# Cross-attention and feed-forward on eight cores: value projections made in the first units, third and fourth key products later

**Profiler page.** The page is one execution under the profiler, slowest core; times in us unless marked ns, Lnnn a source line. Parts: engine busy times, 40 slices in busy tenths (PEclk is TensorE's granted clock), DMA queues, the critical chain, the costliest instruction groups (busy, mean ns, idle before and its releaser), DMA issues.

```text
span 355.5 us, 5982 instructions; the slowest of 8 cores (352.4 to 355.5 us)
## 1 busy us (share of the span) xinstructions
PE 338.2 (95%) x1931; PEld 292.8 (82%) x1931; DVE 266.2 (75%) x713; ACT 183.2 (52%) x509; POOL 128.4 (36%) x160
## 2 busy tenths in 40 slices
PE   5869999999999999999999999999999999999996
PEld 5758887778888777878668999899898998999874
DVE  3978789998979995468878669396585775856746
ACT  2847999999987898256734032222331333221120
POOL 9147977777764666046500400300302003000000
PEclk9889999999999999999999999999999999999999
DMA  6992707300003012106001000304004021020006
GB/s 147 256 281 68 167 14 242 114 2 0 3 1 123 1 42 78 59 1 185 2 0 29 32 2 4 119 0 124 0 2 121 2 78 44 2 64 2 0 2 236
DMA packets 14703, 23.56 MB, mean 66 GB/s; under 512 B 3568, under 2 KB 5872, under 8 KB 14192
## 3 DMA queue, kind: packets, MB, share of 16 engines
q1 hardware_dynamic: 14672, 23.17, 21.9%
HBM read 20.28 MB, written 2.10 MB: 63 GB/s over the span
## 4 chain that ended last, share of the span: by engine, by line
PE 74%; DVE 11%; DMA 4%; ACT 4%; POOL 3%; issue 2%; SPq 2%; DVEq 0%; POOLq 0%; ACTq 0%
PE banks L897 23%; PE banks L735 22%; PE banks L664 15%; DVE probs L1508 4%; DMA wk_raw<-Wk 4%; PE banks L892 3%; PE banks L577 2%; PE banks L757 2%; PE banks L587 2%; DVE pT L1338 2%; ACT probs L1127 1%; PE banks L707 1%; SPq L494 1%; DVE xrow L1686 1%; POOL wk L1845 1%
## 5 line engine op out<-in xcount | busy, mean ns | idle before, releaser
L897 PEld LDWEIGHTS banks<-w2s,hid 128*128 128x128 f32 x576 | 76.4, 189 | 2.6
L897 PE MATMUL banks<-w2s,hid 128*128 128x270 f32 x576 | 77.7, 289 | 0.0
L1228 ACT ACTIVATE hid<-hid_raw 128x512 fp32r<-128x512 f32 x32 | 20.2, 633 | 93.9 <-DVE hid_raw L1568 93.9
L1952 POOL TENSOR_TENSOR w_raw<-w_raw 128x256 f32<-128x256 f32 x28 | 24.2, 865 | 116.0 <-DMA w_raw<-Wf 114.3
L1686 DVE TENSOR_TENSOR xrow<-banks,xrow 128x540 f32<-128x540 f32 (+1 forms) x64 | 45.0, 709 | 19.1 <-PE banks L897 18.4
L1127 ACT ACTIVATE probs<-probs,neg_top 128x154 f32<-128x154 f32 x128 | 52.5, 418 | 3.1 <-DVE neg_top L1508 3.0
L735 PE MATMUL banks<-xops,w1s 128*128 128x512 f32 x210 | 53.0, 393 | 0.0
L735 PEld LDWEIGHTS banks<-xops,w1s 128*128 128x128 f32 x210 | 38.3, 188 | 7.7 <-DVE hid_raw L1568 0.5
L1508 DVE CUSTOM_DVE_ANT_0 probs<-banks,bias,rstd 128x154 f32<-128x154 f32 x128 | 40.6, 373 | 4.4 <-PE banks L577 2.9
L1906 POOL TENSOR_TENSOR normed<-probs,inv_total 128x512 f32<-128x512 f32 x32 | 33.4, 1043 | 21.9 <-DVE inv_total L1517 21.7
L577 PE MATMUL banks<-keys,qT 128*128 128x308 f32 x128 | 27.6, 326 | 4.5 <-DVE qT L1338 2.7
(11 more groups left out here) (155 smaller groups left out, 603.7 us busy)
## 6 DMA issues: line engine op xcount, KB each, us to landing
w_raw<-Wf SPq DMA_DIRECT2D x16, 512.0 KB, 4.1
out<-xrow SPq DMA_DIRECT2D x8, 256.0 KB, 2.2
wq_raw<-Wq SPq DMA_DIRECT2D x4, 256.0 KB, 12.2
wk_raw<-Wk SPq DMA_DIRECT2D x4, 256.0 KB, 11.5
xT_raw<-xT SPq DMA_DIRECT2D x4, 256.0 KB, 8.1
xrow<-x SPq DMA_DIRECT2D x4, 256.0 KB, 12.3
wv_raw<-Wv SPq DMA_DIRECT2D x1, 1024.0 KB, 15.6
xT_raw<-xT SPq DMA_DIRECT2D x1, 1024.0 KB, 5.9
```

The lines of the kernel that those rows point to most:

```text
L897: done = pe.matmul(y_place(p, t, s)[:, half, 0:DZ // 2], rows, w2(p, i, b)[:, cols], start=(i == 0 and m == 0), stop=(i == 1 and m == 2))
L1952: nc.gpsimd.tensor_tensor(own[:, to, :], own[:, one, :], own[:, two_, :], op).then_inc(w1_sums, 1)
```

**Starting point.**

- time, median of 3 runs: 357.33 us
- profiled execution, span of the slowest core: 355.5 us
- spans of the eight cores: 352.4 to 355.5 us
- TensorE busy: 338.2 us, 95%
- VectorE busy: 266.2 us, 75%
- ScalarE busy: 183.2 us, 52%
- GpSimd busy: 128.4 us, 36%
- TensorE busy, 10 to 20 us and 20 to 30 us: 7.30 and 7.59 us
- granted clock, 20 to 30 us: 0.83
- VectorE reading one head's scores (L1508): 373 ns mean, 128 times

**Computes.**

```python
# x (4, 2048, 512), ctx (4, 154, 512), 16 heads of 32, float32
q = einsum(layernorm(x), Wq); k = einsum(ctx, Wk); v = einsum(ctx, Wv)
p = softmax(where(mask == 0, -inf, q @ k.T / sqrt(32)))
x = x + (p @ v) @ Wo.T
h = relu(mole(layernorm(x), W1, b1, A1, B1, R1))       # hidden size 2048
out = x + mole(h, W2, b2, A2, B2, R2)
# mole(x) = x @ W + b + 1/8 * (softmax-gated mixture of 3 low-rank experts, rank 8)
```

**Change tried.** The four chunks of value weights are loaded behind `wk1`, in two halves with a semaphore each, and ahead of `wq1`; `wk2` and `wk3` are loaded last of the weights. The value products V0 and V1 are made in units 1 and 2, the key products K2 and K3 in units 3 and 5. V1 leaves the spare bank and takes its turn in the two others. The conversions move with the products: value chunks ahead of unit 0, `wk2` and `wk3` in units 2 to 4.

```diff
 PLAN = {
-    0: [("M", 1), ("K", 1), ("K", 2)],
-    1: [("M", 2)],
-    2: [("Q", 0, 1, WHOLE)],
-    3: [("K", 3)],
+    0: [("K", 1)],
+    1: [("M", 1), ("V", 0)],
+    2: [("V", 1), ("Q", 0, 1, WHOLE), ("M", 2)],
+    3: [("K", 2)],
     4: [("Q", 0, 2, WHOLE)],
-    6: [("V", 0), ("V", 1)],
-    7: [("Q", 0, 3, 0), ("Q", 0, 3, 1)],
+    5: [("K", 3)],
+    6: [("Q", 0, 3, 0)],
+    7: [("Q", 0, 3, 1)],
...
-SPARE = [("M", 1), ("M", 2), ("V", 1)]
+SPARE = [("M", 1), ("M", 2)]
...
 PREPARE_HI = {
-    0: [("wq", 1), ("wk", 3)],
-    1: [("wq", 2), ("wv", 0), ("wv", 1), ("wv", 2)],
-    3: [("wv", 3), ("wq", 3), ("lora", 0)],
-    4: [("lora", 1)],
+    1: [("wq", 1)],
+    2: [("wk", 2)],
+    3: [("wq", 2), ("wk", 3), ("lora", 0)],
+    4: [("wq", 3), ("lora", 1)],
...
 PREPARE_LO = {
-    0: [("centre", 1), ("stats", 0, 1), ("wq", 1), ("stats", 0, 2)],
-    1: [("centre", 2), ("stats", 0, 3), ("wq", 2)],
-    2: [("centre", 3)],
+    0: [("stats", 0, 1)],
+    1: [("centre", 1), ("stats", 0, 2)],
+    2: [("wq", 1), ("stats", 0, 3)],
+    3: [("centre", 2), ("centre", 3), ("wq", 2)],
...
 POWERS = {
-    0: [("stats", 0, 1), ("stats", 0, 2)],
-    1: [("stats", 0, 3), ("wk", 3)],
+    0: [("stats", 0, 1), ("wv", 3), ("stats", 0, 2)],
+    1: [("stats", 0, 3)],
+    2: [("wk", 2)],
+    4: [("wk", 3)],
...
 POOL = {
     0: [("key1",)],
-    1: [("wv", 0), ("wv", 1)],
-    2: [("wv", 2)],
-    3: [("wv", 3)],
...
+                sp.dma_start(wk_raw[:, 1, LO, :, :], Wk[:, 1, :, :]).then_inc(loaded["wk1"], 16)
+                sp.dma_start(wv_raw[:, LO, 0:2, :], Wv[:, 0:2, :]).then_inc(loaded["wv"], 16)
+                sp.dma_start(wv_raw[:, LO, 2:C, :], Wv[:, 2:C, :]).then_inc(loaded["wv_later"], 16)
                 for g in range(1, G):
-                    sp.dma_start(wk_raw[:, g, LO, :, :], Wk[:, g, :, :]).then_inc(loaded[f"wk{g}"], 16)
                     sp.dma_start(wq_raw[:, g, LO, :, :], Wq[:, g, :, :]).then_inc(loaded[f"wq{g}"], 16)
                     sp.dma_start(xrow0[:, g, 0:D], x_rows[0, :, g, :]).then_inc(x0_loaded[g], 16)
-                sp.dma_start(wv_raw[:, LO, :, :], Wv).then_inc(loaded["wv"], 16)
+                for g in range(2, G):
+                    sp.dma_start(wk_raw[:, g, LO, :, :], Wk[:, g, :, :]).then_inc(loaded[f"wk{g}"], 16)
...
# ScalarE, ahead of unit 0
                 prepare(("wk", 1))
-                prepare(("wk", 2))
+                for c in range(C):
+                    prepare(("wv", c))
...
# GpSimd, ahead of unit 0
                 prepare(("wk", 1))
-                prepare(("wk", 2))
+                for c in range(C - 1):
+                    prepare(("wv", c))
```

More of the change, by code:

```diff
@@ L387, in build @@
         loaded = {n: sem(f"{n}_loaded") for n in
-                  ["ctx", "wk0", "wk1", "wk2", "wk3", "wq0", "wq1", "wq2", "wq3", "wv", "wo", "xT1", "x1", "x1_again", "mask0", "mask1", "ar", "b",
+                  ["ctx", "wk0", "wk1", "wk2", "wk3", "wq0", "wq1", "wq2", "wq3", "wv", "wv_later", "wo", "xT1", "x1", "x1_again", "mask0", "mask1", "ar", "b",
                    "w1_0", "w2_0"]}
@@ L1051, in prepare @@
                         w, w_in = (wv, wv_raw) if what == "wv" else (wo, wo_raw)
-                        act.wait_ge(loaded[what], 16)
+                        act.wait_ge(loaded["wv_later" if what == "wv" and a[1] >= 2 else what], 16)
                         copy(w[:, HI, a[1], :], w_in[:, LO, a[1], :]).then_inc(whi[what], 1)
```

**Predicted.** It took TensorE, starving after the first scores, and VectorE, setting the pace from about 50 us, as the bounds. Terms: 357.3 - 3.4 - 0.7 + 2.7 + 1.8 = 357.7 us; predicted 357.6 us, range 354.3 to 361.0.

**Effect.** Change in run time: +2.2%.

The changed kernel takes 365.49 us (median of 5 runs, 364.37 to 365.83) against 357.33 us before: ratio 1.0225, 95% interval 1.0209 to 1.0242. It is 8.2 us slower. The profiled execution's slowest core spans 363.8 us, 8.3 us more than before.

The account below looks back on a forecast made before the run.

Parts of the forecast that it names:

- an outcome given a chance of 0.04: Whole kernel: slower than before by over 2%, chance 0.04; within 2% had 0.94, faster by over 2% had 0.02.
- Gain from the wait ahead of the third keys' product: Unit 0: moving K2 away removes its 2.40 us wait for the low weight half and its slow run, minus 3.4 us.
- Wait of the first value product: First value product: waits about 2.5 us for the last low chunk on GpSimd and runs partly slow, plus 2.7 us.
- Bank wait of the third keys' product: Unit 3: K2 waits until VectorE, after reading the scores, empties the second value product's bank, plus 1.8 us.
- Later relief of ScalarE and VectorE: ScalarE converts four value chunks in idle time, relieving it and VectorE later: minus 0.7 us, an estimate, of 1.14 us lost.
- The strongest way to a slower end: Front: value weights land near 27 us, ScalarE's conversions hold back softmax and GpSimd, TensorE's clock falls again: 361 us.

**Why the prediction was wrong.**

The prediction was 357.6 us (its terms add up to 357.7), no change, between 354.3 and 361.0 us; the kernel took 365.49 us, an outcome given a chance of 0.04. The main cause of the outcome is the later place of what used to come early: the fourth keys' product in unit 5 makes its eight copies collide with the load of the second tile's rows on SyncE, and the means and conversions of the query weights come too late for the query products. With the load put ahead of those copies, the means and conversions moved one unit earlier and a bank of its own for the second value product, the changed kernel took 359.68 us, so these account for 5.8 of the 8.2 us; the load alone gave back 2.4 us (363.09 us), the other edits without it 2.9 us (362.64 us).

- **Gain from the wait ahead of the third keys' product, forecast 3.4 us: not there.** In the kernel before, TensorE waited 2.40 us for the low half of these weights and then ran the product slowly, and moving it away was to give that back. The row was true of one core only. On the other seven cores of the same execution the second and third keys' products stand as one unbroken group of 24 matmuls, of 3.4 to 4.6 us, as on core 0:

```profile
22.13 3.57 PE L664 MATMUL banks<-ctxT,wk 128*128 128x256 f32 x24
```

  The core with the wait spanned 355.5 us and the next one, without it, 355.1 us. The metric is the slowest of eight cores, and a wait for a load that one core shows need not be what bounds the others. At the first transposition, in unit 3, the changed kernel was 4.4 us behind in the median of the cores, a little more than what the extra products cost (5.5 us of value products less 1.7 us of keys): no sign of the gain. On the one core with the wait it was 3.4 us behind, so even there about 1 us of gain shows at most.

- **Wait of the first value product, forecast 2.7 us: not there either.** It waited for nothing on the slowest core and 0.45 us on two others; the value weights' low halves came between 20.9 and 26.7 us, as the product at 25.31 us consumed them. Their last load, put near 25 us, had landed by 22.07 us. This error and the one before nearly cancel (-3.4 and +2.7 us), by luck.

- **Bank wait of the third keys' product, forecast 1.8 us: measured 1.84 us, but it was worth nothing by itself.** The size is partly luck. The sum had 1.9 us of value halves against 1.7 us of TensorE's own work; measured were 1.16 us for this bank's halves and some 0.65 us of TensorE's work. With a bank of its own for the second value product the kernel took 366.55 us, no better than 365.49 us. VectorE does its work in the order of its program: scores, value halves, query halves, then centring and low weights. TensorE met the same queue one product later and waited 1.70 us for query weights. The wait had the right size and the wrong meaning.

- **Query weights: not in the sum.** The change moves the column means of the third and fourth query weights from unit 1 to unit 2, and centring and low halves behind them, in tables that the text did not price. In the changed kernel the third query product waits 1.43 to 1.45 us for its weights on six of eight cores, and the last one 1.00 to 1.08 us on all eight. Moving means and conversions back one unit ended these waits and gave 362.97 us, 2.5 us back. This is the first missing term.

- **The load of the second tile's rows: not in the sum.** The conditions of SyncE's list were not followed past the first loads. The third and fourth keys each need eight copies of 0.6 us to issue. With the fourth product in unit 5 the last eight held the queue from 53.8 to 59.7 us, and the load behind them left then, 3.4 us after the query product that it has to wait for; in the kernel before it left 0.03 us after that product, at 53.25 us. ScalarE waited 3.92 us on the slowest core, TensorE stood idle for 3.6 us of ten and then ran at a clock of 0.74. Delaying only this load in the kernel before, with nothing else changed, cost 3.6 us (360.91 us). This is the second missing term. The Trainium skill's page "DMA: Bandwidth & Descriptors", section "Anatomy of one DMA — SWDGE (gpsimd) path", says that DMA engines do not wait on semaphores and that such waits happen on the issuing sequencer before dispatch; the trace agrees, as this load left 3.4 us after its own condition held, behind copies that had waited on SyncE for the keys.

- **Later relief of ScalarE and VectorE, forecast 0.7 us: lost in the above.** In 60 to 70 us both were busy less (6.08 and 5.80 us, against 9.61 and 9.93 before), but because they waited.

- **The strongest way to a slower end named the value weights' landing and 361 us.** That is not how it came out slower. It looked at the front of the kernel alone; the second of the value weights' halves was converted by 23.2 us, and ScalarE's first exponentials began at 23.1 us, against 23.0 us before.

The order of the load and the copies is not the whole of the second cause: with the load first, ScalarE waited 2.91 us for the copies, as it takes the next product out over their staging place. With the fourth keys' product one unit earlier neither was waited for by more than 0.2 us, and the delay grew by 0.1 us after the seventh transposition in place of 2.9 us; but the query weights came later still, by 1.65 us counted from the first transposition, and the kernel took 364.88 us. With the means early as well it took 362.39 us, only 0.6 us less than with the means early alone. The cause of the last 2.3 us, left with the load first, the means early and the extra bank together, was not settled: 0.6 to 1.0 us of waiting for the copies remained on three cores, and the third keys' and query products still stand close behind the value products.

**What to carry to other kernels.**

When products are moved in a pipeline with in-order engines, follow each moved product to everything that hangs on it, small copies and the load that stands behind them in the same queue above all: here the late start of a load that nobody had touched cost 3.6 us by itself in the kernel before. A wait that ends on an in-order engine's queue is only worth its length if that engine has nothing else in the way; ask what the next wait would be when it is gone. And read a wait that begins with a load on all cores before it enters the sum.

**What the hardware showed that was not expected.**

- **A short idle time costs twice.** On the slowest core of the changed kernel TensorE stood idle for 3.6 us between 60 and 70 us, and the granted clock of the next ten was 0.74, a mean of stretches at the full level of 2.4 GHz and at the lower of 1.2 GHz. The low stretch, in a row of windows (TensorE, its weight loads, VectorE, ScalarE, GpSimd, clock, DMA):

```profile
68.42:75.24 6.82, 5.40 (x16) 4.40 (x17) 5.93 (x20) 5.66 (x21) 3.01 (x3) 0.50 0.48 187
```

  It splits the cores: on five the clock fell like this between 65 and 71 us, after ScalarE's waits of 2.0 to 4.3 us for the load, and they span 360.4 to 363.8 us; on the three with waits of 0.8 to 1.4 us it did not, and they span 357.9 to 359.0 us. How much of this is the wait and how much the clock was not separated. In the run with a bank of its own for the second value product, twelve matmuls took 5.46 us in place of 3.03 us behind waits of 1.34 and 1.70 us. The Trainium skill's page "TensorE: Matmul & The Clock Gate", section "What's actually happening", gives 1.2 GHz as the level of an array that was idle; the trace agrees, with 0.50 of the full clock here.

- **Issuing a small copy costs SyncE as much as a large load.** The twenty copies of 38.5 KB took 0.59 us each (median) of SyncE's queue, the 1 MB load 0.35 to 0.57 us. The Trainium skill's page "DMA: Bandwidth & Descriptors", section "Issuing engines are not separate DMA queues", calls the sequencer's time to start a DMA usually small beside the transfer. For these copies it was not: one landed 1.9 us after issue (median), eight held the queue for 5.0 and 5.9 us, and they decided when the load left.

- **The same load takes different times on different cores.** In the kernel before with the load delayed, it landed 4.9 to 5.3 us after issue on cores 1, 3, 5 and 7, and 6.6 to 7.6 us on cores 0, 2, 4 and 6. ScalarE waited 1.5 to 1.9 us on the first and 2.8 to 3.8 us on the others, whose spans were 356.5 to 359.0 us against 352.9 to 354.6 us. The slowest core decides, so the time rose by 3.6 us where the median of the cores moved by 1.6 us. Which cores are slow is not fixed: in the changed kernel's profiled execution they are 1, 2, 5 and 7 (7.5 to 7.6 us, against 5.1 to 5.6 us on the others), again one of each neighbouring pair (0 and 1, 2 and 3, and so on). The cause was not tried.
